# Reading the expert numbers of four pairs of slots at once, in layer 1's experts

## The chip, the cores and the metric

One core of one Trainium2 chip runs the whole program. The metric is device time in microseconds (us), the median of the runs. The core has five engines with queues of their own: TensorE (PE; its weight loads are listed as PEld), VectorE (DVE), ScalarE (ACT), GpSimd (POOL) and SyncE (SP).
## The reference, cut to what matters

Two transformer layers over 4096 tokens of width 256. The change lies in layer 1's mixture of experts, where each token goes to 2 of 8 experts:

```python
scores, idx = jax.lax.top_k(logits, K)                    # K = 2 of E = 8
p1 = einsum('bsh,eoh->bseo', nf, mlp1_weight) + mlp1_bias # H 256 -> 2 x 256
g = jnp.minimum(p1[..., 0::2], LIMIT)
lin = jnp.clip(p1[..., 1::2], -LIMIT, LIMIT)
act = g * jax.nn.sigmoid(ALPHA * g) * (lin + 1.0)
p2 = einsum('bsei,ehi->bseh', act, mlp2_weight) + mlp2_bias
```

## The kernel before

An earlier stage sorts the tokens by expert into 72 slots of 128 rows, each slot belonging to one expert. Which one is a number that only the run knows: it stands in the tile `eid`, one int32 for each slot. `experts1` (L994) works through the slots in 36 pairs. Its loops are unrolled, so each engine's queue is a fixed list, in which pairs overlap.

TensorE's queue is written by `body(n, u)` (L1284): for each n it does `layer1(n + 1)`, `turn_x(n + 2)`, `layer2(n - 1)`, `turn_a(n)`. `turn_x` transposes a pair's rows (4 small matmuls, L1236). `layer1` reads the pair's two expert numbers, then does six matmuls whose weights lie at an address computed from them (L1247, and L1249 for the bias), into the one buffer `psP`. `turn_a` transposes the activations of a pair, split into three bfloat16 parts (12 matmuls, L1260); it waits for POOL's third part. `layer2` does 14 matmuls with the second weights (L1272, L1274). The numbers read in `layer1(n)` stay in registers until `layer2(n)`.

The reading is done by `experts(n)` (L1224). It becomes, on PE's sequencer, one TENSOR_LOAD that fills the registers, and for each number read two instructions, FUSED_REGOPS and SEQ_ASSERT, which test that it lies between 0 and 7.

The other engines do this for each pair n:

- VectorE, `activate`: `g` (L1137) and `lin` (L1138) out of `psP`; the product with the sigmoid, `gl` (L1141); `r1` (L1144); part 0 (L1146); the remainder `r2` (L1147).
- ScalarE, in the order that its `body` (L1202) sets: `copy_x` of a pair ahead (L1170), `sigmoid` (L1175), `copy_y` (L1191), `copy_a` (L1184), and `second` (L1179), which makes part 1 from `r2`.
- POOL: `third` (L1094) makes part 2, then two indirect DMAs give rows back.

So one pair's way is: `layer1`, VectorE's `g`, ScalarE's sigmoid, `gl` to `r2`, ScalarE's `second`, POOL's `third`, `turn_a`, ScalarE's `copy_a`, `layer2`.

Of the kernel before, what the change touches and what calls it, by code (L numbers as in the profile page):

```python
# [49 lines left out]
NE = 8  # L50
# [940 lines left out]
        core.end_phase()  # L991

def experts1(core, T):  # L994

# [2 lines left out]
    nc = core.nc  # L999
    with ExitStack() as st:  # L1000
# [58 lines left out]
        def over_pairs(eng, lo, hi, body):  # L1059

            for n in range(lo, hi):
                body(n, n % 2)

        def uses(n, u):

            return 8 * (n - u)

        with nc.Block() as block:
            @block.sync
            def _(sp):  # L1070
                sp.dma_start(b1h[:, :], T.mb1_dram.partition_broadcast(P)).then_inc(tab_in, 16)
                for u in range(2):
                    sp.dma_start(xs[u][:, :, :], xd[u]).then_inc(x_in[u], 16)
                sp.dma_start(bk[:, :], T.back_dram.rearrange("(s p) o -> s (p o)", p=P)).then_inc(bk_in, 16)
                sp.dma_start(w2[:, :, :, :], T.m2_dram.rearrange("e (k p) d -> p e k d", p=P)).then_inc(tab2_in, 16)
                sp.dma_start(b2h[:, :], T.mb2_dram.partition_broadcast(P)).then_inc(tab2_in, 16)

                def load(n, u):
                    sp.wait_ge(x_turned, n + 1)
                    sp.dma_start(xs[u][:, :, :], pair_of(xd, n)).then_inc(x_in[u], 16)  # L1080

                over_pairs(sp, 2, NP, load)
                load(NP, 0)
                sp.wait_ge(x_in[0], uses(NP, 0) + 16)
# [129 lines left out]
            @block.tensor  # L1214
            def _(pe):
                pe.sem_inc(x_turned, 2)
                pe.sem_inc(hidden, 2)
                pe.sem_inc(a_turned, 2)
                pe.sem_inc(result, 1)
                pe.wait_ge(T.m1_in, 16)  # L1220
                pe.wait_ge(tab_in, 16)
                pe.wait_ge(row_ok, 2)

                def experts(n):  # L1224

                    _, values = nc.values_load_multi_w_load_instructions(
                        T.eid[0:1, bass.ds(2 * n, 2)], engines=[mybir.EngineType.PE], min_val=0, max_val=NE - 1)
                    return values

                def turn_x(n, u):  # L1230
                    pe.wait_ge(x_in[u], uses(n, u) + 16)
                    pe.wait_ge(xT_ready, n + 1)
                    for s in range(2):
                        for k in range(KD):
                            c = (s * KD + k) * P
                            t = pe.transpose(psX[u][:, c:c + P], xs[u][:, s, k * P:k * P + P], T.idb[:, :])  # L1236
                    t.then_inc(x_turned, 1)

                chosen = {}

                def layer1(n, u):
                    es = chosen[n] = experts(n)
                    pe.wait_ge(xT_ready, n + 3)
                    pe.wait_ge(clipped, n + 1)
                    for s, e in enumerate(es):
                        for k in range(KD):
                            pe.matmul(psP[:, s * W:s * W + W], xT[u][:, s, k, :],  # L1247
                                      w1f[:, bass.ds(e * (KD * W) + k * W, W)], start=(k == 0), stop=False)
                        m = pe.matmul(psP[:, s * W:s * W + W], row[:, :], b1h[:, bass.ds(e * W, W)],  # L1249
                                      start=False, stop=True)  # L1250
                    m.then_inc(hidden, 1)

                def turn_a(n, u):
                    pe.wait_ge(split, n + 1)
                    pe.wait_ge(aT_ready, n + 1)
                    for s in range(2):
                        for a in range(NPT):
                            for k in range(KF):
                                c = s * 1024 + a * F1 + k * P
                                t = pe.transpose(psA[:, c:c + P], parts[u][:, a, s, k * P:k * P + P], T.idb[:, :])  # L1260
                    t.then_inc(a_turned, 1)

                def layer2(n, u):
                    es = chosen.pop(n)
                    pe.wait_ge(aT_ready, n + 2)
                    pe.wait_ge(y_ready, n + 1)
                    for s, e in enumerate(es):
                        dst = psY[u][:, s * D:s * D + D]
                        for a in range(NPT):
                            for k in range(KF):  # L1270
                                c = a * F1 + k * P
                                pe.matmul(dst, aT[:, s, c:c + P], w2f[:, bass.ds(e * (KF * D) + k * D, D)],  # L1272
                                          start=(a == 0 and k == 0), stop=False)
                        m = pe.matmul(dst, row[:, :], b2h[:, bass.ds(e * D, D)], start=False, stop=True)  # L1274
                    m.then_inc(result, 1)

                turn_x(0, 0)
                layer1(0, 0)
                turn_x(1, 1)
                layer1(1, 1)  # L1280
                turn_x(2, 0)
                turn_a(0, 0)

                def body(n, u):  # L1284
                    layer1(n + 1, 1 - u)
                    turn_x(n + 2, u)
                    layer2(n - 1, 1 - u)
                    turn_a(n, u)

                pe.wait_ge(tab2_in, 32)  # L1290
                body(1, 1)
                pe.wait_ge(bk_float, 1)
                pe.transpose(psY[1][:, 0:SLOT1], bkf[:, :], T.idf[0:SLOT1, 0:SLOT1]).then_inc(bk_turned, 1)
                pe.wait_ge(back_ok, 1)
                over_pairs(pe, 2, NP - 1, body)
                layer2(NP - 2, 0)
                turn_a(NP - 1, 1)
                layer2(NP - 1, 1)
# [777 lines left out]
def build(nc, ins, out):  # L2076
    with ExitStack() as stack:
# [46 lines left out]
        with ExitStack() as st:  # L2124
            T.nf = core.sb("nf", [P, NT, D], BF16, st)
            T.ss = core.sb("ss", [P, NT], F32, st)
            open_stacks(core, T, 1, st)
            T.X = T.rows
            norm_project(core, T, 1, x1_dram, ins["wqkv1"], T.X)
            open_values(core, T, 1, st)  # L2130
            scores_of_layer1(core, T)
            route(core, T, 1)
            attention(core, T, 1, T.rows)

            as_rows = lambda t: t[:, :, :].rearrange("p b t -> p (b t)").bitcast(F32).rearrange("p (t d) -> p t d", d=D)
            T.rows_x = [as_rows(t) for t in T.qX + T.kX]
            experts1(core, T)
            combine(core, T, 1, T.rows, x1_dram, ins["wo1"], out)
# [53 lines left out]
```

## Time and profile before

| | |
|---|---|
| median of 3 runs | 2911.99 us (2904.47 to 2916.83) |
| the profiled execution | 2911.77 us, its span 2910.1 us |
| mean granted TensorE clock over the span | 0.924 |
| busy share of the span | PE 86%, DVE 67%, ACT 60%, POOL 25% |
| layer 1's experts | from 2646.77 us (first transposes) to about 2824.5 us of the span |

The shares are means over stages with different limits. The change is in one stage of some 178 us, so the rows to read are that stage's: how long one pair takes, which wait ends last in it, and what the sequencer does between two groups of matmuls. The granted clock is 1.00 at 2.4 GHz and 0.50 at 1.2 GHz.

### The profile page before, as it was taken

The page shows a single profiled execution, that of the slowest core. Times are in us where ns is not written, and L with a number is a line of the kernel's source. Part 1 is how long each engine was busy: PE and PEld are TensorE (multiplying, and loading weights), DVE is VectorE, ACT ScalarE, POOL GpSimd, SP SyncE. Part 2 cuts the span into 40 slices and gives each one's busy share as a digit, 9 for nine tenths or more (in the row PEclk, how much of TensorE's full clock was granted, in tenths as well). Part 3 has the DMA queues.
Part 4 walks back from the last instruction along what each step waited for, and adds up shares of the span by engine and source line. Part 5 has one row for each costly group of instructions (what it writes and reads, how often), then busy time and mean ns, then how long its engine had stood idle before and what let it go on. Part 6 is the DMA issues. An engine that isn't in the chain of part 4 may idle for free. (4 is left out here: it accounts for less than half of the span.)

```text
span 2910.1 us, 53737 instructions
## 1 busy us (share of the span) xinstructions
PE 2491.3 (86%) x19303; PEld 1211.9 (42%) x19322; DVE 1950.1 (67%) x3844; ACT 1746.5 (60%) x3800; POOL 734.0 (25%) x914
## 2 busy tenths in 40 slices
PE   6768999999999989999876468787999999996865
PEld 4533333333343336666643223233333333333654
DVE  6668888888888701211476587566888878844867
ACT  2315777777777853333544415555777777785866
POOL 2244112111111210000334344454111111113760
PEclk9859999999999989999988658788999999998999
DMA  5651203403312330111445600212232032002325
GB/s 176 186 125 55 43 18 46 101 27 45 52 25 29 117 140 30 32 32 32 142 143 129 153 13 26 55 20 26 57 52 46 16 45 52 2 2 89 129 77 179
DMA packets 136781, 201.04 MB, mean 69 GB/s; under 512 B 19884, under 2 KB 106868, under 8 KB 136036
## 3 DMA queue, kind: packets, MB, share of 16 engines
q1 hardware_dynamic: 114948, 136.09, 21.0%
q0 software_dynamic: 19296, 55.53, 5.5%
q10 hardware_dynamic: 2304, 6.29, 1.3%
q8 instruction: 148, 2.42, 0.4%
q14 instruction: 85, 0.70, 0.1%
HBM read 121.88 MB, written 75.44 MB: 68 GB/s over the span
## 5 line engine op out<-in xcount | busy, mean ns | idle before, releaser
L2057 DVE TENSOR_REDUCE s_piece<-s_psM 128x1 f32<-128x512 f32 (+3 forms) x2560 | 1383.4, 602 | 327.6 <-PE s_psM L1944 209.9
L2040 ACT ACTIVATE s_pr<-s_psS 128x512 f32<-128x512 f32 (+3 forms) x1280 | 590.2, 541 | 210.2 <-PE s_psS L1973 202.2
L2040 ACT ACTIVATE w<-s_psS 128x512 f32<-128x512 f32 (+3 forms) x1280 | 589.8, 542 | 185.0 <-PE s_psS L1973 178.2
L1973 PE MATMUL s_psS<-w 64*128 64x512 bf16 (+7 forms) x2560 | 445.4, 352 | 19.9 <-DMA w<-s_rows 16.3
L1944 PE MATMUL s_psM<-s_kX,s_qX 64*128 64x512 bf16 (+3 forms) x1280 | 414.1, 373 | 34.3 <-DVEq L2047 16.1
L1944 PE MATMUL s_psM<-w 64*128 64x512 bf16 (+3 forms) x1280 | 406.0, 365 | 29.8 <-DVE s_piece L2057 15.3
L1973 PE MATMUL s_psS<-s_qX,s_kX 64*128 64x512 bf16 (+3 forms) x1280 | 352.2, 362 | 13.3 <-DMA s_qY<-s_rows 10.2
L1973 PE MATMUL s_psS<-s_qY,s_kY 34*128 34x512 bf16 (+3 forms) x1280 | 354.3, 360 | 0.0
L1991 PE MATMUL s_psV<-s_pr,s_va 128*32 128x512 f32 (+3 forms) x2560 | 312.3, 561 | 44.9 <-POOL s_pr L1863 44.9
L1991 PE MATMUL s_psV<-w,s_va 128*32 128x512 f32 (+3 forms) x2560 | 303.0, 546 | 4.7 <-POOL w L1863 4.7
L1973 PEld LDWEIGHTS s_psS<-w 34*128 34x128 bf16 (+1 forms) x2560 | 174.4, 95 | 228.6 <-ACT w L2040 128.3
L1948 PE MATMUL s_psM<-half_mask,half_id 64*128 64x128 bf16 (+1 forms) x2048 | 254.4, 210 | 0.0
L1948 PEld LDWEIGHTS s_psM<-half_mask,half_id 64*128 64x128 bf16 x2048 | 187.7, 99 | 70.2 <-issue 15.4
L933 ACT ACTIVATE e_hT<-e_psG,e_b 128x128 f32<-128x128 f32 x320 | 86.8, 382 | 179.5 <-PE e_psG L966 179.5
L1973 PEld LDWEIGHTS s_psS<-s_qX,s_kX 64*128 64x128 bf16 x1280 | 107.1, 96 | 200.2 <-ACT s_pr L2040 124.2
L1944 PEld LDWEIGHTS s_psM<-s_kX,s_qX 64*128 64x128 bf16 x1280 | 108.8, 95 | 191.4 <-DVE s_piece L2057 149.1
L1944 PEld LDWEIGHTS s_psM<-w 64*128 64x128 bf16 x1280 | 107.8, 94 | 187.3 <-DVE s_piece L2057 153.2
L1863 POOL TENSOR_SCALAR_AFFINE_SELECT w<-w 128x512 f32<-128x512 f32 x128 | 81.3, 635 | 372.7 <-ACT w L2040 372.6
L1863 POOL TENSOR_SCALAR_AFFINE_SELECT s_pr<-s_pr 128x512 f32<-128x512 f32 x128 | 81.4, 636 | 350.8 <-ACT s_pr L2040 350.5
L890 DVE COPY e_h<-e_psH 128x1024 f32<-128x1024 f32 x41 | 50.2, 1224 | 171.0 <-PE e_psH L957 171.0
L528 PE MATMUL a_psQ<-a_xT,a_w 128*128 128x512 f32 x256 | 133.4, 664 | 33.0 <-ACT a_xT L452 33.0
L1912 POOL TENSOR_TENSOR rows<-s_turned,s_rcp 128x256 f32<-128x256 f32 x64 | 39.7, 620 | 455.4 <-DVE s_rcp L2070 452.1
(208 smaller groups left out, 3259.4 us busy)
## 6 DMA issues: line engine op xcount, KB each, us to landing
w<-qk SPq DMA_DIRECT2D x168, 128.0 KB, 8.9
w<-in_w POOLq DMA_DIRECT2D x16, 1024.0 KB, 15.2
qk<-a_sp SPq DMA_DIRECT2D x32, 384.0 KB, 3.1
qk<-a_sp SPq DMA_DIRECT2D x96, 128.0 KB, 2.4
e_xs<-sorted SPq DMA_DIRECT2D x79, 128.0 KB, 2.1
v<-a_vs SPq DMA_DIRECT2D x32, 256.0 KB, 3.1
s_raw<-v SPq DMA_DIRECT2D x16, 512.0 KB, 3.4
s_qX<-qk SPq DMA_DIRECT2D x56, 128.0 KB, 5.7
```

The costliest lines, as they stand in the source:

```text
L528: m = pe.matmul(psQ[n % NQ][:, :], w[:, k, blk * P:blk * P + P], xT[c % 2][:, k, :], start=(k == 0), stop=(k == KD - 1))
L890: dve.tensor_copy(h[:, :], psH[:, :]).then_inc(h_ready, 1)
L933: r = act.activation(hT[:, f * P:f * P + P], psG[:, f * P:f * P + P], ACT.Relu, bias=b1[:, bass.ds(e * FC + f, 1)])
L1863: pool.affine_select(block_, block_, [[0, HG], [1, P]], ALU.is_ge, fill, 0, -1)\
L1912: pool.tensor_tensor(dst, view[:, :, :, 0:DH], bc(rcp[c % 2][:, :, :], 3, DH), ALU.mult)\
L1944: x = pe.matmul(bank[:, 0:w], qX[par][side, h // 2, i * P:i * P + P], kX[par][side, h // 2, kc * CH:kc * CH + w], start=True, stop=(kc < c))
L1948: x = pe.matmul(bank[:, w - P + 64 * (part ^ h % 2):w], T.half_id[side, part, :], T.half_mask[side, part, 64 * (part ^ h % 2):P], start=False,
L1973: x = pe.matmul(psS[slot % RS][:, a:CH], kk[par][rows_, h // 2, j * P:j * P + P], qq[par][rows_, h // 2, c * CH + a:c * CH + CH], start=op ...
L1991: x = pe.matmul(psV[32 * h:32 * h + 32, a:CH], va[par][:, j, h, :], pr[:, (HG * g + h) % NPB, a:CH], start=(j == 0), stop=(j == CT * c + C ...
L2040: act.activation(pr[:, (HG * g + h) % NPB, a:CH], psS[slot % RS][:, a:CH], ACT.Exp, scale=float(DH) ** -0.5).then_inc(exped, plan.fills_s( ...
L2057: dve.tensor_reduce(piece[c % 2][:, i4, h, kc:kc + 1], psM[slot % RM][:, 0:w], AX.X, ALU.max, negate=True).then_inc(reduced, plan.fills_m( ...
```

## The change

`experts(n)` is still called for each pair. Only where n is a multiple of four does it load, and then it loads eight numbers, for the pairs n to n + 3, and keeps them as register values; the other calls hand out what is there. With 36 pairs the loads stand at the pairs 0, 4, 8, ..., 32.

```diff
+PAIRS_LOADED = 4
+
+
 def experts1(core, T):
...
                 pe.wait_ge(tab_in, 16)
                 pe.wait_ge(row_ok, 2)
 
+                numbers = {}
+
                 def experts(n):
 
-                    _, values = nc.values_load_multi_w_load_instructions(
-                        T.eid[0:1, bass.ds(2 * n, 2)], engines=[mybir.EngineType.PE], min_val=0, max_val=NE - 1)
-                    return values
+                    if n % PAIRS_LOADED == 0:
+                        _, values = nc.values_load_multi_w_load_instructions(
+                            T.eid[0:1, bass.ds(2 * n, 2 * PAIRS_LOADED)], engines=[mybir.EngineType.PE],
+                            min_val=0, max_val=NE - 1)
+                        for i in range(PAIRS_LOADED):
+                            numbers[n + i] = values[2 * i:2 * i + 2]
+                    return numbers.pop(n)
```

Over the whole program PE's queue holds 27 TENSOR_LOADs fewer (30 in place of 57). The tests of the numbers are as many as before, and the queues of the other engines are the same. From here on the lines of the changed kernel are numbered 3 to 9 higher.

On PE's queue this stands between the transposes of one pair (e_psA) and the first matmuls of `layer1` two pairs later (e_psP), where the later pair is a multiple of four. Before:

```order
L1260 MATMUL e_psA<-idb,e_parts 128x128 x12
L1226 TENSOR_LOAD eid
L1226 ISA x4
L1247 ISA
L1247 MATMUL e_psP<-nf,e_xT 128x512
L1247 ISA
L1247 MATMUL e_psP<-nf,e_xT 128x512
```

And in the changed kernel, at the same place:

```order
L1269 MATMUL e_psA<-idb,e_parts 128x128 x12
L1232 TENSOR_LOAD eid
L1232 ISA x16
L1256 ISA
L1256 MATMUL e_psP<-nf,e_xT 128x512
L1256 ISA
L1256 MATMUL e_psP<-nf,e_xT 128x512
```

The load and the tests stand where they stood; the tests are 16 in place of 4 (two instructions for each of eight numbers). At the other three pairs of a group the queue of before reads as in the first piece, and the queue of the changed kernel, again between e_psA and e_psP, reads:

```order
L1269 MATMUL e_psA<-idb,e_parts 128x128 x12
L1256 ISA
L1256 MATMUL e_psP<-nf,e_xT 128x512
L1256 ISA
L1256 MATMUL e_psP<-nf,e_xT 128x512
L1258 ISA
L1258 MATMUL e_psP<-e_b1h,e_row 128x512
```

There nothing is left between them but the address computation (L1256 ISA), which both kernels have.

## Rows read from the trace of the kernel before

**Rows 1.** Busy time by engine in the steady part of the stage (granted clock behind POOL)

```profile
2712.00:2816.00 104.00, 88.71 (x835) 67.88 (x845) 88.55 (x140) 87.66 (x118) 80.78 (x70) 1.00 0.25 89
```

**Rows 2.** VectorE's last operation of a pair, L1147, 2711 to 2819 us

```profile
L1147 DVE TENSOR_TENSOR e_r<-e_r,e_parts x25: 691/692/693, 2711.0 to 2817.9; 128x512 f32<-128x512 f32 x25
```

**Rows 3.** Who waited for whom in the stage: total us, times, longest

```profile
DVE e_g L1137 <- PE e_psP L1249: 35.7, 34, 16.6
PEld e_psP L1247 <- issue: 33.5, 41, 5.1
```

**Rows 4.** Pairs 10 to 12 in order of time (start, duration, engine)

```profile
2706.67 0.69 DVE L1147 TENSOR_TENSOR e_r<-e_r,e_parts 128x512 f32<-128x512 f32 x1
...
2707.39 0.62 ACT L1179 CAST e_parts<-e_r 128x512 bf16<-128x512 f32 x1 [0.17 <-DVE e_r L1147]
...
2707.72 0.69 DVE L1137 TENSOR_SCALAR e_g<-e_psP 128x512 f32<-128x512 f32 x1 [0.36 <-PE e_psP L1249]
...
2707.94 0.59 ACT L1170 COPY e_xT<-e_psX 128x512 bf16<-128x512 bf16 x1
2708.10 1.16 POOL L1094 TENSOR_TENSOR e_parts<-e_r,e_parts 128x512 bf16<-128x512 f32 x1 [0.53 <-ACT e_parts L1179]
...
2708.45 0.63 ACT L1175 ACTIVATE e_sg<-e_g 128x512 f32<-128x512 f32 x1
...
2709.11 0.69 DVE L1141 TENSOR_TENSOR e_gl<-e_g,e_sg 128x512 f32<-128x512 f32 x1
...
2709.31 0.67 PEld L1260 LDWEIGHTS e_psA<-idb,e_parts 128*128 128x128 bf16 x12 [0.15 <-POOL e_parts L1094]
...
2710.76 0.23 PEld L1247 LDWEIGHTS e_psP<-nf,e_xT 128*128 128x128 bf16 x2 [0.78 <-issue]
...
2711.02 0.69 DVE L1147 TENSOR_TENSOR e_r<-e_r,e_parts 128x512 f32<-128x512 f32 x1
...
2712.27 0.69 DVE L1137 TENSOR_SCALAR e_g<-e_psP 128x512 f32<-128x512 f32 x1 [0.56 <-PE e_psP L1249]
```

**Rows 5.** The read of pair 12 on PE's sequencer: count, ns min/median/max, first and last start

```profile
L1226 PEldq FUSED_REGOPS  x2: 151/151/151, 2710.0 to 2710.3; - x2
L1226 PEldq SEQ_ASSERT  x2: 18/18/18, 2710.2 to 2710.5; - x2
L1226 PEldq TENSOR_LOAD <-eid x1: 548/548/548, 2709.4 to 2709.4; - x1
```

**Rows 6.** All loads of two numbers, and layer 0's loads of one number

```profile
L1226 PEldq TENSOR_LOAD <-eid x36: 531/543/558, 2646.8 to 2811.7; - x36
...
L952 PEldq TENSOR_LOAD <-eid x41: 296/300/494, 1068.8 to 1401.9; - x41
```

**Rows 7.** The stage's first pair, in order of time

```profile
2648.22 0.23 PEld L1247 LDWEIGHTS e_psP<-nf,e_xT 128*128 128x128 bf16 x2 [1.11 <-issue]
...
2651.01 0.69 DVE L1137 TENSOR_SCALAR e_g<-e_psP 128x512 f32<-128x512 f32 x1 [16.65 <-PE e_psP L1249]
```

**Rows 8.** PE's first matmul after three gaps, the gap in brackets

```profile
1514.51 1.22 PE L528 MATMUL a_psQ<-a_xT,a_w 128*128 128x512 f32 x1 [4.38 <-ACT a_xT L452]
...
1568.74 0.70 PE L528 MATMUL a_psQ<-a_xT,a_w 128*128 128x512 f32 x1 [3.70 <-ACT a_xT L452]
...
2365.87 0.60 PE L1973 MATMUL s_psS<-s_qX,s_kX 64*128 64x512 bf16 x1 [3.15 <-DMA s_qY<-s_rows]
```

**Rows 9.** Busy time and clock: the stage's start, and after these gaps

```profile
2646.00:2656.00 10.00, 3.35 (x13) 1.67 (x14) 3.93 (x7) 2.19 (x4) 0.27 (x1) 0.50 0.60 188
2366.00:2372.00 6.00, 6.00 (x35) 1.98 (x33) 3.76 (x7) 3.23 (x6) 0.00 (x0) 0.50 0.01 3
1514.00:1519.00 5.00, 4.49 (x6) 1.89 (x7) 2.98 (x7) 2.11 (x4) 2.70 (x3) 0.50 0.34 93
1569.00:1574.00 5.00, 5.00 (x16) 2.70 (x15) 2.97 (x6) 1.35 (x3) 3.46 (x3) 1.00 0.38 104
```

## The prediction

> **What bounds the kernel now.** The stage of layer 1's experts is what matters, so I read its windows first. In its steady part no engine is full: of 104.00 us PE is busy 88.71, DVE 88.55, ACT 87.66, POOL 80.78, at a granted clock of 1.00 [rows 1]. So it is bound by a ring of waits, not by an engine. One pair takes (2817.9 - 2711.0) / 24 = 4.454 us, from VectorE's last operation of a pair to the next pair's [rows 2].
>
> The waits name two candidates: VectorE's first operation of a pair waits for `layer1`, 35.7 us in all, of which 16.6 are the stage's start, and the weight load of `layer1` waits for "issue", that is for nothing but its own sequencer, 33.5 us [rows 3]. The rows in order of time show two rings [rows 4].
>
> The first goes round in two pairs. `r2` starts at 2706.67; ScalarE's cast 2707.39; POOL's `third` 2708.10, ending 2709.26; the transposes of `turn_a` 2709.31; then the read, and the weight load of `layer1` at 2710.76; VectorE's `g` at 2712.27. From `g` to `r2` it is 2711.02 - 2707.72 = 3.30, so the next `r2` of this ring is at 2715.57: 8.90 us for two pairs, 4.45 for one. That is the measured pace.
>
> The second goes round in one pair and leaves PE out. `r2` 2706.67, cast 2707.39, then in ScalarE's order `copy_x` 2707.94 and sigmoid 2708.45, VectorE's `gl` 2709.11, `r2` 2711.02: 4.35 us. `gl` waits for the sigmoid, and the sigmoid stands behind the cast of the pair before, so an earlier `layer1` doesn't shorten this ring.
>
> The read itself: the sequencer starts the load at 2709.4, just after POOL's end (the transposes are handed on at once), and it takes 0.548; two tests of a number follow; the weight load comes at 2710.76 [rows 4, 5]. PE's weight loads of the transposes end at 2709.98, so PE stands idle for 0.78 us, the bracket of that row.
>
> **The change, part by part.** *At 27 of 36 pairs the read goes.* The weight load of `layer1` can follow the transposes directly, 0.78 us earlier. The first ring falls to 8.90 - 0.78 = 8.12, or 4.06 a pair. But the second ring now binds: 4.35. Of 0.78 us only 4.45 - 4.35 = 0.10 is gained at a pair; the rest becomes VectorE's wait for the sigmoid.
>
> *At 9 pairs eight numbers are read.* The tests: from the load's end at 2709.95 to the weight load is 0.81 us, of which 0.26 lies behind the last test's start at 2710.5; 0.55 is left for two numbers, 0.28 each. Six more numbers cost 6 x 0.28 = 1.68. The load itself: one number takes 0.300, two take 0.543 [rows 6], so 0.243 for each further number, and six more cost 1.46. Together the read grows by 3.14 us, from 1.36 to some 4.5. A load of eight is in no row. From below, it could cost what a load of two does: growth 1.68. From above, eight single loads, 8 x 0.300 - 0.543 = 1.86, and 0.30 for a test (the row starts, rounded, are 0.3 apart): growth 3.66. I take 3.14, since the two lengths that the trace has lie on a line that gives it.
>
> The Trainium skill, "Runtime: NRT & Kernel Launch", section on instruction fetch mechanics, says that loading registers costs about 200 ns each, in bulk too. By that page the eight would take 1.6 us, an estimate, and the read would grow by 2.7; the trace's two lengths agree in kind, at 243 ns.
>
> What is queued behind the read: `layer1`, `turn_x`, `layer2` and the next `turn_a` on PE; VectorE waits for the first of them. In the first ring the read pair's `r2` comes 8.90 + 3.14 after the `r2` two pairs back, and the pair between took 4.35, so it follows that one after 7.69 us. A group of four takes 7.69 + 3 x 4.35 = 20.74 against 4 x 4.454 = 17.82: 2.92 longer. Nothing hides this: the reads of a group are one block in front of one pair, where before each was mostly under the 4.35 that ring two needs anyway. Eight groups, 4 to 32, give 23.4. The read of pair 0 stands at the stage's start, where the pairs run one after the other, so it costs its 3.14; nothing is counted back for pairs 1 to 3. Sum without the clock: 23.4 + 3.1 = 26.5 us.
>
> *The clock.* At a long read PE now idles 0.78 + 3.14 = 3.9 us. Of three gaps of that size that began at a clock of 1.00 and are shown, 4.38, 3.70 and 3.15 us, two were followed by a clock of 0.50 (1514 to 1519, and 2366 to 2372 at full PE work) and one by 1.00 [rows 8, 9]. At 0.50 the way from the first weight load of `layer1` to `g` takes 2651.01 - 2648.22 = 2.79 us [rows 7, 9] in place of 2712.27 - 2710.76 = 1.51: 1.28 more, all on the path. The pair after it: PE's own work for a pair, from the weight load of `layer1` to the end of the transposes, is about 3.6 at full clock (an estimate: 4.45 less the bracket 0.78). If the clock stays low for some 3.5 us, the next `layer1` comes at 3.6 + 1.75 = 5.35, its `g` at 6.86, and VectorE is free at 2.79 + 3.30 + 0.69 = 6.78: nothing more is lost. If it stays low for 6 us, as after 2366, `layer1` comes at 6.6 and `g` at 8.1; its `r2` is then at 11.4 where the second ring would give 6.09 + 4.35 = 10.44: 1.0 more. I take 0.5. So 1.78 at a read where the clock falls. Pair 0 has it already. At two in three to all of the eight, say six: 10.7 us.
>
> Sum: 26.5 + 10.7 = 37.2. The profiled execution took 2911.77 us, 0.2 under the median of the runs, so it stands for them: 2911.8 + 37.2 = 2949.
>
> *Registers.* Eight numbers and two older pairs are held at once; the changed queue shows no instruction added for it.
>
> **The rivals.** *The clock holds.* PE works until just before the gap and at once behind it, as at 1569, where the clock stayed at 1.00. Then 26.5: 2938. Against it are the two other gaps.
>
> *A load is a fixed price.* The eight come in the time of the two, 0.55, and only the tests grow, by 1.68. A group is then 4.55 + 1.68 + 13.05 = 19.28, 1.46 longer; with pair 0, 8 x 1.46 + 1.7 = 13.4: 2925, and 2936 if the clock falls as above. For it: nine loads in place of 36 would spread a fixed part. Against it: one number took 0.300 and not the time of two [rows 6]. The Trainium skill speaks for it: its page "DMA: Bandwidth & Descriptors", section on latency and other measured facts, gives a load a floor of about 600 ns and says that the compiler unrolls four times to spread it. The trace's 300 ns for one number is under that floor.
>
> *The clock stays low over a group.* At half clock PE needs 2 x 3.6 = 7.2 a pair, above both rings. Three more pairs at 7.2 - 4.35 = 2.85, eight times, is 68 on top: above 3010. For it: the stage began at 0.50 with PE busy a third. Against it: PE has full work behind a read, and at the same start the clock came back.
>
> *Not slower: the long read is hidden.* If the sequencer came to the load some 3 us before POOL's end, beside the matmuls of `layer2`, the read would keep its 1.36 of exposure. Group: 4.55 + 13.05 = 17.60, 0.22 less than before; eight of them, -1.8 us: 2910, no change. It decides where the exposed growth is under 0.22 us. Against it: the load starts at 2709.4, 0.1 behind POOL's end and not earlier, so the sequencer seems to halt at the semaphore that the transposes wait for. Even then the second ring keeps it from being faster by 0.5%.
>
> **How the numbers follow.** Forecast 0.62; clock holds 0.17; fixed price 0.12; low over the group 0.05; hidden 0.04. 2949. The range goes from the fixed price without the clock, 2924, to the upper price with the clock falling at all eight and 1.0 behind it: 3.66 + 8 x 3.44 + 8 x 2.28 = 49.4, so 2962; it leaves out the last two cases and some of the edges. About 0.5% (14.6 us) is what a measurement of this kernel can tell from no change, given runs that spread over 0.4%. Over it on the slow side are the forecast, the held clock, the low clock and a part of the fixed price: 0.88. Within it the rest of the fixed price and most of the hidden read: 0.09. Faster: 0.03, for what I have not seen.
>
> **What the profile will show.** Nine loads of about 2.0 us (0.55 if the price is fixed) and 72 tests of unchanged length. Before `layer1`, nine idle times of PE near 3.9 us, and none for "issue" at the other pairs. VectorE's `r2` at a pace of 4.35 in three pairs, and 7.7 (clock held) or 9.0 (clock fell) in the fourth. Behind most of the reads a clock of 0.50. ACT's and POOL's own durations as before. I would be wrong if the load's length is not linear, if the three short pairs run under 4.35 (the sigmoid then is not what holds `gl`), or if PE's clock takes another course behind the gap.

## The result and the profile after

The changed kernel is slower: 2924.93 us median of 8 runs (2920.42 to 2930.93) beside 2912.05 us of 8 runs of before on the same chip (2892.39 to 2916.83). The ratio over all these runs is 1.0062, with a 95% interval of [1.0041, 1.0083], which is 12 to 24 us (the quotient of the two medians alone is 1.0044). I had said 2949, which is 1.0128 of 2911.8, with a range from 2924 to 2962. The direction was right; the size was less than half of what I said, near the range's lower end.

The profiled execution took 2920.42 us (span 2918.7, mean granted clock 0.922). Its span is only 8.6 us above that of before, but single spans don't compare well here: what lies outside the stage is the same code, and took 2910.1 - 178.0 = 2732.1 us in before and 2918.7 - 199.0 = 2719.7 us in after. So I compare the stage itself, by one measure for every run: from the first weight load of `turn_x` to the end of the stage's last matmul. By it the stage took 177.97 us before (2646.77 to 2824.74) and 198.99 us after (2634.41 to 2833.40): **21.0 us longer**, within the 12 to 24 of the timed runs. (The expectations below speak of 178.6 and 199.6, with an end somewhat later.)

VectorE's `r2` (now L1150), the last 25 of the 36 as in [rows 2]:

```profile
L1150 DVE TENSOR_TENSOR e_r<-e_r,e_parts x25: 691/693/694, 2704.5 to 2826.5; 128x512 f32<-128x512 f32 x25
```

That is (2826.5 - 2704.5) / 24 = 5.083 us a pair, where it was 4.455. The same windows of the steady part as [rows 1] show no engine with more to do, but every engine with fewer instructions done in 104 us, and a clock under 1:

```profile
2706.00:2810.00 104.00, 87.95 (x731) 59.19 (x732) 75.46 (x121) 73.62 (x100) 68.27 (x63) 0.94 0.23 78
```

The waits of the stage, to be read beside [rows 3]:

```profile
DVE e_g L1140 <- PE e_psP L1258: 47.7, 12, 18.6
PEld e_psP L1256 <- issue: 34.7, 27, 5.1
```

The sum of "issue" ahead of `layer1` is as before (34.7 against 33.5), though 27 reads are gone: 23.3 us of the 34.7 now lie in the nine gaps behind the reads, 2.39 to 2.94 us each, where 36 reads shared the time before. Of the rest, 7.0 us are two waits at the stage's start that both kernels have (5.14 and 1.86). VectorE's waits for `layer1` went from 34 to 12, with 12 us more in all. The reads themselves, all of the stage and those of pair 20 (to be read beside [rows 5, 6]):

```profile
L1232 PEldq FUSED_REGOPS  x72: 146/146/157, 2635.1 to 2806.7; - x72
L1232 PEldq SEQ_ASSERT  x72: 18/18/26, 2635.3 to 2806.9; - x72
L1232 PEldq TENSOR_LOAD <-eid x9: 587/592/613, 2634.5 to 2804.0; - x9
```

```profile
L1232 PEldq FUSED_REGOPS  x8: 146/146/151, 2743.6 to 2745.8; - x8
L1232 PEldq SEQ_ASSERT  x8: 18/18/18, 2743.8 to 2746.0; - x8
L1232 PEldq TENSOR_LOAD <-eid x1: 590/590/590, 2743.0 to 2743.0; - x1
```

A load of eight numbers takes 0.592 us, not 2.0. The tests are a row of eight, one each (2745.8 - 2743.6) / 7 = 0.31 us in these rounded starts, and they are now the longer part. In order of time, pairs 18 to 21:

```profile
2737.36 1.15 POOL L1097 TENSOR_TENSOR e_parts<-e_r,e_parts 128x512 bf16<-128x512 f32 x1 [0.53 <-ACT e_parts L1182]
...
2738.32 0.74 DVE L1144 TENSOR_TENSOR e_gl<-e_g,e_sg 128x512 f32<-128x512 f32 x1 [0.50 <-ACT e_sg L1178]
2738.56 0.67 PEld L1269 LDWEIGHTS e_psA<-idb,e_parts 128*128 128x128 bf16 x12 [0.46 <-POOL e_parts L1097]
2739.19 0.15 PEld L1256 LDWEIGHTS e_psP<-nf,e_xT 128*128 128x128 bf16 x2
...
2740.28 0.69 DVE L1150 TENSOR_TENSOR e_r<-e_r,e_parts 128x512 f32<-128x512 f32 x1
...
2742.91 0.67 PEld L1269 LDWEIGHTS e_psA<-idb,e_parts 128*128 128x128 bf16 x12 [0.47 <-POOL e_parts L1097]
...
2744.63 0.69 DVE L1150 TENSOR_TENSOR e_r<-e_r,e_parts 128x512 f32<-128x512 f32 x1
...
2746.25 0.23 PEld L1256 LDWEIGHTS e_psP<-nf,e_xT 128*128 128x128 bf16 x2 [2.67 <-issue]
2746.26 1.03 PE L1256 MATMUL e_psP<-nf,e_xT 128*128 x2 [2.50 <-issue]
...
2752.52 0.69 DVE L1150 TENSOR_TENSOR e_r<-e_r,e_parts 128x512 f32<-128x512 f32 x1
```

Pair 19 has no read: its `layer1` (2739.19) follows the transposes of POOL's last pair at once, and its `r2` comes 4.35 after the one before. Pair 20 reads: the same transposes at 2742.91, then 2.67 us without a weight load (2.50 without a matmul), then `layer1`, and `r2` 7.89 after the one before. (My first section says that the engine does nothing while its sequencer works. That is too strong: the load starts at 2743.0, and the weight loads of the transposes, handed on before, run until 2743.58.) Wherever an idle time of PE ahead of `layer1` is given below, it is that of its weight loads; at these reads that of its matmuls is some 0.17 us shorter. The clock of the two microseconds that begin with `layer1` at the eight reads of pairs 4 to 32 (columns as in [rows 1]; the granted clock is the number behind POOL's):

```profile
2665.03:2667.03 2.00, 2.00 (x15) 1.32 (x16) 0.49 (x1) 0.27 (x1) 1.84 (x2) 1.00 0.16 66
2685.30:2687.30 2.00, 1.99 (x5) 0.81 (x6) 0.00 (x0) 0.00 (x0) 1.81 (x3) 0.50 0.99 264
2706.00:2708.00 2.00, 1.99 (x15) 1.32 (x16) 0.49 (x1) 0.27 (x1) 1.84 (x2) 1.00 0.11 45
2725.36:2727.36 2.00, 2.00 (x6) 0.80 (x7) 0.00 (x0) 0.00 (x0) 1.84 (x2) 0.54 0.15 61
2746.25:2748.25 2.00, 1.99 (x5) 0.81 (x6) 0.00 (x0) 0.00 (x0) 1.84 (x2) 0.50 0.13 43
2767.05:2769.05 2.00, 1.99 (x5) 0.81 (x6) 0.00 (x0) 0.00 (x0) 1.84 (x2) 0.50 0.16 66
2787.77:2789.77 2.00, 1.99 (x15) 1.32 (x16) 0.49 (x1) 0.27 (x1) 1.84 (x2) 1.00 0.16 64
2807.19:2809.19 2.00, 2.00 (x6) 0.85 (x7) 0.00 (x0) 0.00 (x0) 1.84 (x2) 0.56 0.11 45
```

PE is busy for the whole two microseconds in every row, but does 5 or 6 matmuls where the clock fell and 15 where it held. It fell at five of the eight. The steps between `r2` show it: 6.30 to 6.36 us at the pairs 4, 12 and 28, 7.57 to 7.89 at 8, 16, 20, 24 and 32, and 4.35 at nearly all the others (4.82 and 4.83 at the pairs 6 and 7, as before the change).

### The profile page after: what moved, and what is told of

Same layout as the page of the kernel before. It is cut to its first block and busy times, and to the rows that moved or that the text cites. A ratio compares the mean times of both kernels' runs of the same rounds, so it can differ in the third digit from the quotient of the medians.

```text
span 2918.7 us, 53728 instructions
## 1 busy us (share of the span) xinstructions
PE 2506.0 (86%) x19321; PEld 1214.1 (42%) x19322; DVE 1947.9 (67%) x3844; ACT 1744.9 (60%) x3800; POOL 729.3 (25%) x914
## 5 line engine op out<-in xcount | busy, mean ns | idle before, releaser
L1957 PEld LDWEIGHTS s_psM<-half_mask,half_id 64*128 64x128 bf16 x2048 | 187.2, 98 | 68.3 <-issue 12.7
L933 ACT ACTIVATE e_hT<-e_psG,e_b 128x128 f32<-128x128 f32 x320 | 87.1, 383 | 178.6 <-PE e_psG L966 178.6
L976 PE MATMUL e_psY<-w,e_hT 128*128 x640 | 148.5, 385 | 3.2 <-issue 2.1
```

The source lines that it names most:

```text
L933: r = act.activation(hT[:, f * P:f * P + P], psG[:, f * P:f * P + P], ACT.Relu, bias=b1[:, bass.ds(e * FC + f, 1)])
L976: m = pe.matmul(psY[:, 0:D], hT[:, f * P:f * P + P], w2f[:, bass.ds(e * (FC * D) + f * D, D)], start=(f == 0), stop=(f == FC - 1))
L1957: x = pe.matmul(bank[:, w - P + 64 * (part ^ h % 2):w], T.half_id[side, part, :], T.half_mask[side, part, 64 * (part ^ h % 2):P], start=False,
```

## The experiments

What had to be explained: why the stage grew by 21 us and not by 37, and why the short pairs stop at 4.35. **My theory** after the result: all steps of the sum hold but one, the price of the load, which is paid for a group of numbers and not for each; what the change costs is then the row of tests in front of one pair, and the clock behind it. **The rival** was that the load or its place costs something that its row doesn't show, and that the tests are cheap. On the ring: the prediction's theory was that the sigmoid's place behind the cast and `copy_x` sets 4.35; its rival, that something else on VectorE's way does.

All figures in one table. Stage and pace (as above, over the last 25 pairs) come from each run's profile, the ratio from its timed runs and those of before beside them on the same chip; e8 ran once, for its loads alone.

| run | stage us | pace us | loads: count, median ns | ratio to before [95%] |
|---|---|---|---|---|
| before | 177.97 | 4.455 | 36, 543 | |
| changed kernel | 198.99 | 5.083 | 9, 592 | 1.0062 [1.0041, 1.0083] |
| e1 tests at each pair | 177.35 | 4.42 | 9, 593 | 1.0003 [0.9983, 1.0023] |
| e2 groups of two pairs | 183.40 | 4.63 | 18, 332 | 1.0006 [0.9988, 1.0023] |
| e3 no tests | 175.18 | 4.35 | 9, 592 | 0.9988 [0.9976, 1.0001] |
| e4 before, sigmoid first | 179.73 | 4.46 | 36, 540 | 0.9978 [0.9960, 0.9996] |
| e5 no tests, sigmoid first | 176.59 | 4.35 | 9, 592 | 1.0004 [0.9986, 1.0023] |
| e6 before, read ahead | 177.94 | 4.41 | 36, 546 | 0.9999 [0.9981, 1.0016] |
| e7 e6, sigmoid first | 178.26 | 4.41 | 36, 544 | 1.0011 [0.9994, 1.0027] |
| e9 e3, half of `third` | 170.81 | 4.30 | 9, 589 | 0.9980 [0.9959, 1.0001] |
| e10 e9, sigmoid first | 162.37 | 3.99 | 9, 592 | 0.9958 [0.9937, 0.9979] |
| e11 load from an odd slot | 216.67 | 5.60 | 9, 2029 | 1.0135 [1.0104, 1.0166] |
| e12 changed kernel again | 201.80 | 5.08 | 9, 592 | 1.0081 [1.0048, 1.0115] |

The ratios of e3 and e4 differ from 1 by 1 and 2 thousandths, which these intervals hardly tell from nothing; the stage lengths tell more. e4's ratio can't come from the stage, which was longer than before's.

**e1, the tests spread again.** The load of eight stays; each pair tests its own two numbers.

```diff
-                            T.eid[...], engines=[...], min_val=0, max_val=NE - 1)
+                            T.eid[...], engines=[...])
...
-                    return numbers.pop(n)
+                    return [nc.s_assert_within(e, 0, NE - 1) for e in numbers.pop(n)]
```

> The changed kernel, but the tests of a pair's two numbers stand at that pair; only the load of eight is made once for four pairs. Theory 1 (the tests, bunched in front of one pair, are the loss; the load of eight costs about what a load of two does): the pair with the load has a read of 0.59 + 0.56 + 0.26 = 1.4 us, as before, and takes 4.6 us; the others take 4.35. A group of four 17.65 us against 17.82: the stage 177 us (before 178.6, changed kernel 199.6), the time that of before within noise, no fall of the clock. Rival (one block in front of one pair is the loss, whatever is in it; the load counts): the load pair stays above 6 us and the stage near 195.

The whole loss is gone: 198.99 to 177.35 us. From pair 10 on the pairs with a load take 4.58 to 4.68, the others 4.35, and the clock doesn't fall in the steady part. The number of instructions is that of the changed kernel. So the loss was where the tests stand, not what they are.

```profile
L1150 DVE TENSOR_TENSOR e_r<-e_r,e_parts x25: 691/693/693, 2695.5 to 2801.5; 128x512 f32<-128x512 f32 x25
```

**e2, groups of two pairs**: `PAIRS_LOADED = 2`, so loads of four numbers, with the tests of four numbers (eight instructions) in a row.

> The changed kernel with four numbers in a load (two pairs). Theory 1: a load of four takes 0.55 to 0.59 us, the tests grow by 2 x 0.28 = 0.56; the pair with the load takes 5.15 us, the other 4.35; a group of two 9.50 against 8.91, 17 times, and 0.6 at the start: the stage 189 us, the time 10 us above before. The idle of TensorE is then 1.4 us and the clock holds. Rival (the clock's falls are the loss, not the tests): without falls the stage is within 3 us of before. Rival (a load costs 0.24 us for each further number): the load takes 1.03 us and the stage is 198.

```profile
L1232 PEldq TENSOR_LOAD <-eid x18: 327/332/352, 2641.0 to 2806.6; - x18
```

Four numbers take 0.332 us, less than two (0.543 in [rows 6]): the price is not a line through one and two. PE's idle time ahead of `layer1` is 1.11 to 1.17 us at the reads of the steady part, and the clock stood at 1.00 behind every one of them. From pair 10 on the pairs with a load take 4.88 to 4.94, the others 4.35; the stage is 5.4 us longer than before. Theory 1 had said 5.15 and a stage of 189, since it still priced the load at 0.55 or more; with 0.332 its pair is 4.55 - 0.21 + 0.56 = 4.90. So the rival of the falls is out: the clock held, and the two more tests in a row cost time all the same.

**e3, no tests**: the load of eight of the changed kernel, its numbers not tested.

> The changed kernel without the tests of the numbers (the load of eight stays). Theory 1: the read is 0.59 + 0.3 = 0.9 us in one pair of four and gone in three; ring two holds all pairs at 4.35: the stage 178.6 - 35 x 0.10 = 175 us, the time 3 us under before, no fall of the clock. Rival (the first ring alone sets the pace, ring two is no bound): pairs at 4.06 to 4.2 and the stage near 167.

From pair 10 on all pairs take 4.35, and the stage 175.18 us, 2.8 less than before. That is the gain that the removed reads can give against the second ring (36 x 0.10 = 3.6), and no more.

**e4, e5, the sigmoid ahead of `copy_x`**: on before and on e3, in ScalarE's order.

```diff
+                    sigmoid(n + 1)
                     copy_x(n + 2, u)
-                    sigmoid(n + 1)
```

> The kernel before, with ScalarE's sigmoid of a pair put ahead of copy_x, so that the second ring loses 0.5 us (3.85 a pair). Theory 1 (before, the first ring with the read in it binds, at 4.45): the pace stays 4.45 and the stage within 2 us of 178.6. Rival (ring two binds before as well): the pace falls under 4.3 and the stage under 173.

> Eight numbers in a load and no tests, as in the run without tests, and ScalarE's sigmoid ahead of copy_x. Theory 1 (ring two, with the sigmoid behind cast and copy_x, is what holds the short pairs at 4.35): ring one without a read, 8.12 / 2 = 4.06, binds instead, with 0.2 to 0.3 more at the pair with the load; the pace of pairs 11 to 35 is 4.1 to 4.15, the stage 166 to 168 us (the pairs that POOL holds at 4.83 keep that), the time some 10 us under before. Rival (something else, VectorE's own chain or POOL, holds the pairs at 4.35): the pace stays 4.35 and the stage at 175.

e4 came as its theory 1 said: with the read still in the first ring, the sigmoid's place changes nothing in the pace (4.46). Its stage is longer by 1.8 us for two steps near the start (4.75 and 5.64 at the pairs 3 and 4, in place of 4.41 and 4.54), where the clock was 0.50.

e5 is a miss that mattered: the sigmoid ended 0.4 us earlier, and the pace stayed at 4.35. One pair of it in order of time:

```profile
2742.06 0.69 DVE L1150 TENSOR_TENSOR e_r<-e_r,e_parts 128x512 f32<-128x512 f32 x1
...
2743.39 0.63 ACT L1178 ACTIVATE e_sg<-e_g 128x512 f32<-128x512 f32 x1
2743.49 1.15 POOL L1097 TENSOR_TENSOR e_parts<-e_r,e_parts 128x512 bf16<-128x512 f32 x1 [0.52 <-ACT e_parts L1182]
...
2744.05 1.14 DVE L1144 TENSOR_TENSOR e_gl<-e_g,e_sg 128x512 f32<-128x512 f32 x1
...
2745.22 0.69 DVE L1147 SCALAR_TENSOR_TENSOR e_r<-e_lin,e_gl 128x512 f32<-128x512 f32 x1
```

`gl` starts at 2744.05 as soon as the sigmoid allows, but takes 1.14 us in place of 0.69 [rows 4], and ends at 2745.19, 0.55 behind POOL's `third` (2743.49 + 1.15 = 2744.64). So what was won on ScalarE was lost on VectorE, beside `third`. `gl` had started, so no semaphore held it: the engines hinder each other in another way too than my first section says.

**e6, e7, the read placed ahead of `turn_a`** (on before: two numbers, with tests; e7 with e4's edit too), where the sequencer could do it before it comes to the semaphore of POOL's `third`.

```diff
-                    es = chosen[n] = experts(n)
+                    es = chosen[n] = chosen.pop(n, None) or experts(n)
...
                     layer2(n - 1, 1 - u)
+                    if n + 2 < NP:
+                        chosen[n + 2] = experts(n + 2)
                     turn_a(n, u)
```

> The kernel before, two numbers and their tests for each pair, but the read stands ahead of turn_a, where the sequencer waits for POOL in any case. Theory 1 (a read costs only where it stands in ring one): the read of 1.1 us fits before POOL's end, ring one is 8.1 and ring two holds 4.35: the stage 175 us, as without tests. Rival (the sequencer's time counts wherever the read stands): the pace stays at 4.45 and the stage at 178.

> Both: the read of two numbers with its tests ahead of turn_a, and the sigmoid ahead of copy_x. Theory 1: neither ring has what held it; the pace of pairs 11 to 35 is 4.06 to 4.1 and the stage 166 us, with all tests kept; the time some 10 us under before. Rival (the sequencer's time counts wherever it stands): pace above 4.3.

Both missed. The pace went to 4.41, not 4.35, so a part of each read still shows, and e7, which should have come to about 4.1, is at 4.41 as well: there `gl` takes 1.06 us and ends 0.55 behind `third`'s end, as in e5. e6's stage is no shorter than before's (177.94 against 177.97): 0.9 us was lost behind the last `r2`, where the granted clock was 0.50 (2821.6 to 2823.6). The last 0.06 of e6's pace stands in its trace, here at one pair:

```profile
L1226 PEldq SEQ_ASSERT  x2: 18/18/18, 2725.8 to 2726.0; - x2
L1226 PEldq TENSOR_LOAD <-eid x1: 551/551/551, 2724.9 to 2724.9; - x1
```

```profile
2724.71 1.16 POOL L1094 TENSOR_TENSOR e_parts<-e_r,e_parts 128x512 bf16<-128x512 f32 x1 [0.66 <-ACT e_parts L1179]
...
2726.20 0.69 PEld L1260 LDWEIGHTS e_psA<-idb,e_parts 128*128 128x128 bf16 x12 [0.53 <-POOL e_parts L1094]
...
2727.10 1.44 ACT L1184 COPY e_aT<-e_psA 128x1536 bf16<-128x1536 bf16 x1 [0.52 <-PE e_psA L1260]
...
2727.64 0.69 DVE L1147 TENSOR_TENSOR e_r<-e_r,e_parts 128x512 f32<-128x512 f32 x1
...
2728.43 0.62 ACT L1179 CAST e_parts<-e_r 128x512 bf16<-128x512 f32 x1
```

The sequencer comes to the load only 0.9 us before `third` ends (2725.87), and the last test starts 0.2 behind that end. So the transposes start 0.33 behind it, not 0.05 as in [rows 4]; `copy_a` comes later by as much, and the next cast, which stands behind it on ScalarE, starts 0.79 behind `r2`, in place of 0.72 in [rows 4]. Over the pairs 11 to 34 that distance is 0.78 on average: the 0.06. POOL's `third` follows the cast and the end of `gl` follows `third`, which is why e7 has the same pace.

**e8, loads of many lengths** (13 loads, with tests, put ahead of the stage's first `turn_x`), each such as this, with another stretch of slots:

```python
nc.values_load_multi_w_load_instructions(T.eid[0:1, 1:9], engines=[mybir.EngineType.PE], min_val=0, max_val=NE - 1)
```

> The kernel before with thirteen loads more (each with its tests) on TensorE's sequencer at the start of the stage: 1, 2, 3, 4, 5, 6, 8, 12 and 16 numbers from the first slot on, 2, 4 and 8 from the second slot on, and 4 from the third; the times of the loads alone are of interest. So far one takes 0.300, two 0.544, four 0.332, eight 0.592. Theory A (a load goes in steps of four numbers, what is left over one by one, at 0.27 to 0.30 a step): three 0.8, five 0.6, six 0.85, twelve 0.87, sixteen 1.15, whatever the first slot. Theory B (steps of sixteen bytes that must begin at a multiple of sixteen): four from the second or third slot take 0.55 or more. Theory C (a length that isn't a multiple of four has a fixed extra 0.2): three and five near 0.55 to 0.6.

| numbers | 1 | 2 | 3 | 4 | 5 | 6 | 8 | 12 | 16 |
|---|---|---|---|---|---|---|---|---|---|
| from the first slot, ns | 315 | 557 | 763 | 343 | 620 | 832 | 594 | 857 | 1105 |
| from the second slot, ns | | 543 | | 1010 | | | 1937 | | |
| from the third slot, ns | | | | 998 | | | | | |

Four of these rows of the trace (four, eight and sixteen numbers from the first slot, and eight from the second), each from its own line:

```profile
L1280 PEldq TENSOR_LOAD <-eid x1: 343/343/343, 2641.8 to 2641.8; - x1
```

```profile
L1283 PEldq TENSOR_LOAD <-eid x1: 594/594/594, 2648.1 to 2648.1; - x1
```

```profile
L1285 PEldq TENSOR_LOAD <-eid x1: 1105/1105/1105, 2655.3 to 2655.3; - x1
```

```profile
L1289 PEldq TENSOR_LOAD <-eid x1: 1937/1937/1937, 2666.6 to 2666.6; - x1
```

From the first slot a load goes in steps of four numbers at 0.25 to 0.34 us each, and what is left over (one, two or three) costs some 0.2 to 0.3 each. From the second or the third slot every number is paid alone. So theory A's lengths hold from the first slot (three 0.76, twelve 0.86), B's condition on the start holds beside them, and C, which had three and five near 0.55 to 0.6, fails at three. So 2.0 us for eight is a real price, of another place; the starts tried are the first three slots only.

**e9, e10, half of `third`**: e3, but POOL makes the third part for the first slot of a pair only, and that of the second stays zero, so a part of the computation is left out; e10 with e4's edit too.

```diff
-                    pool.tensor_tensor(parts[u][:, 2], r2[u][:, :, :], parts[u][:, 1], ALU.subtract)\
+                    pool.tensor_tensor(parts[u][:, 2, 0], r2[u][:, 0, :], parts[u][:, 1, 0], ALU.subtract)\
```

> The kernel with eight numbers in a load and no tests, where POOL's third works on the first slot of a pair only (the second slot's third part is left at zero: this work is left out), so it should take 0.6 us in place of 1.16. Theory 2 (two things hold the short pairs at 4.35, nearly alike: gl can't run beside POOL's third, and the sigmoid stands behind cast and copy_x): the sigmoid still lets gl start only 2.39 us after the r2 of the pair before; the pace is 4.30. Rival (POOL's third alone holds it): under 4.1. Rival (neither): 4.35.

> The same (third on half of a pair, the rest left out) and the sigmoid ahead of copy_x. Theory 2: both holds are gone; gl starts about 2.0 us after the r2 of the pair before and takes 0.7; the pace is 3.9 to 4.0, the stage 162 to 166 us. Rival (POOL's third doesn't hold gl; VectorE's own chain or ScalarE does): the pace stays 4.35.

Both came as expected. e9's `r2`, the last 25:

```profile
L1152 DVE TENSOR_TENSOR e_r<-e_r,e_parts x25: 691/693/693, 2705.4 to 2808.7; 128x512 f32<-128x512 f32 x25
```

With the shorter `third` alone the pace is 4.30, with the sigmoid first alone (e5) 4.35, with both 3.99. In e10:

```profile
2739.28 0.69 DVE L1152 TENSOR_TENSOR e_r<-e_r,e_parts 128x512 f32<-128x512 f32 x1
...
2740.71 0.67 POOL L1099 TENSOR_TENSOR e_parts<-e_r,e_parts 128x256 bf16<-128x256 f32 x1 [0.53 <-ACT e_parts L1184]
...
2741.35 0.69 DVE L1146 TENSOR_TENSOR e_gl<-e_g,e_sg 128x512 f32<-128x512 f32 x1
...
2743.26 0.69 DVE L1152 TENSOR_TENSOR e_r<-e_r,e_parts 128x512 f32<-128x512 f32 x1
```

`third` ends at 2741.38, `gl` begins 0.03 before that and takes 0.69 again, and `r2` follows after 3.98. So two things hold the second ring at nearly the same length: ScalarE's order at 4.30, and `third` beside `gl` at 4.35.

**e11, the load begun at an odd slot**: the changed kernel, with a first load of nine numbers and then eight from slot 9, 17 and so on; the numbers are handed out as before.

```diff
-                            T.eid[0:1, bass.ds(2 * n, 2 * PAIRS_LOADED)], ...
+                            T.eid[0:1, bass.ds(2 * n + (n > 0), 2 * PAIRS_LOADED + (n == 0))], ...
```

> The changed kernel, but each load of eight begins at an odd slot (the first one takes nine numbers), which in the run with the thirteen loads took 1.94 us in place of 0.59. So the load has the length that the prediction gave it. Theory 1: a pair with the load takes 4.55 + 1.40 + 1.68 = 7.6 us where the clock holds and 8.9 to 9.9 where it falls, the others 4.35; the stage 203 us with no fall and 213 to 218 with falls at six to all of eight; the time 25 to 40 us above before. Rival (the load's length is hidden, only the tests count): the stage stays at 199.

```profile
L1232 PEldq TENSOR_LOAD <-eid x9: 877/2029/2059, 2637.8 to 2823.9; - x9
```

This gives the sum its missing term back: the load of eight now takes the 2.0 us that I had assumed. The stage grows by 216.67 - 177.97 = 38.7 us. My sum, with a first load that takes 0.88 in place of 2.0 and with the clock falling at all eight, as it did here, is 26.5 - 1.1 + 8 x 1.78 = 39.6. PE's idle time ahead of `layer1` is 3.89 to 4.14 us at the eight, where the sum had 3.9, and these pairs take 8.23 to 9.27 where it had 7.7 to 9.0. The pairs behind them take 4.35 to 5.42, on average 0.5 over the 4.35, as the sum had it. One of those windows:

```profile
2716.26:2718.26 2.00, 1.99 (x5) 0.81 (x6) 0.00 (x0) 0.00 (x0) 1.68 (x2) 0.50 0.16 66
```

**e12, the changed kernel once more**, unchanged.

> The changed kernel once more, beside the others on one chip. Theory 1: stage 197 to 201 us; pairs with the load 6.3 us where the clock holds and 7.6 to 7.9 where it falls, at four to seven of eight; the time 18 to 21 us above before.

The stage took 201.80 us, 23.8 more than before; the clock fell at six of the eight reads (all but those of the pairs 16 and 32), and the ratio, 1.0081 [1.0048, 1.0115], agrees with the first. That is a little over the expected 201; where it came from is told with the sum below.

## Why the direction was right and the size was not

**The load: the step that failed.** I had reckoned: "one number takes 0.300, two take 0.543 [rows 6], so 0.243 for each further number, and six more cost 1.46". The measured growth is 0.592 - 0.543 = 0.05 us. I laid a line through one and two numbers, and both are left-overs under the first step of four. Nine times 1.46 - 0.05 is 12.7 us too much. That the load's length is not linear I had named as a sign of being wrong. My bound from below, and the rival that a load is a fixed price, put this growth at nothing, which is nearly so; with the clock falling that rival gave 2936, +24, the nearest of all the cases to the stage's 21.0. (The timed ratio, some +18 us, lies between it and its form without the clock, 2925.) By the Trainium skill, "Runtime: NRT & Kernel Launch", section on instruction fetch mechanics, eight would take 1.6 us (an estimate, 200 ns each): the trace's 0.592, of a load from a tile in SBUF, disagrees.

**The tests: right.** 0.28 us each, 1.68 for six more. A held load pair should take 4.55 + 0.05 + 1.68 = 6.28 and takes 6.30 to 6.36; PE's idle time should be 0.78 + 0.05 + 1.68 = 2.51 and is 2.53 to 2.67 from pair 8 on (2.39 at pair 4). e1 shows that this row of tests, and the clock that follows, is the whole loss.

**The clock: right in kind, fewer falls.** I counted six of eight at 1.78 (1.28 on the path and 0.5 behind): five fell, at 7.57 to 7.89 against 6.30 to 6.36, 7.68 against 6.32 on average, so 1.36 each, and the pairs behind them stood at 4.35 to 4.51, so of the 0.5 little came. That the gap would be 3.9 us was wrong with the load, but 2.4 to 2.7 was followed by the same fall. In e12 six fell, in e11, at 3.9 to 4.1 us, all eight; behind e2's 1.1 none in the steady part. My share of six in eight came from the three gaps of [rows 8]; the trace of before has nine gaps of 3.1 to 4.4 us between PE's matmuls that began at 1.00, and the clock fell in or behind eight of them. With gaps as long as I forecast, all eight fall (e11); that five and six fell behind shorter ones is near my six by luck.

**The second ring: the right number for an incomplete reason.** Three short pairs at 4.35 is what came, and "Of 0.78 us only 4.45 - 4.35 = 0.10 is gained at a pair" holds (e3). But I said that `gl` waits for the sigmoid, which stands behind the cast and `copy_x`, and nothing else. That order alone gives 4.30 (e9); POOL's `third` beside `gl` alone gives 4.35 (e5), so it is `third` that binds, by 0.05, and only with both out of the way does the pace fall to 3.99 (e10). By my reason e5 had to gain; it didn't. The changed kernel shows it itself: at the pairs 18 to 21 above, `gl` takes 0.74 in place of 0.69 and ends 0.55 behind `third`'s end (2739.06 against 2738.51).

**Pair 0: 3.14 forecast, 1.83 measured**: `layer1`'s idle time there went from 1.11 [rows 7] to 2.94 us. The load's 0.05 and the tests' 1.68 are 1.73 of it, so the error is the same mistake.

**The sum with what was measured**: eight groups at 4.55 + 1.73 + 3 x 4.35 - 4 x 4.455 = 1.51, and pair 0's 1.8, make 13.9; five falls at 1.36 make 6.8; 20.7 in all, against 21.0. For e12, with six falls, it is 22.1 against 23.8. Of the 1.7 between, 1.5 lie behind the last `r2`: there it is 8.33 us to the stage's end, in place of 6.80 before, and the clock was 0.50:

```profile
2835.20:2838.20 3.00, 3.00 (x14) 1.79 (x13) 0.00 (x0) 0.00 (x0) 1.92 (x2) 0.50 0.31 119
```

From the forecast's 37.2, then, 12.7 went with the load and about 3.9 with the clock (10.7 - 6.8). Two small slips of the prediction change nothing: by its own sum the range's upper end is 2961 and not 2962, and its lower end, 2924, stands as 2925 where that rival is priced.

What stays open: why the clock fell at some of these gaps and held at others of the same length (2.53 at pair 8 and pair 24, where it fell, and 2.54 at pair 28, where it held).

## What to carry to other kernels

Work on an engine's sequencer that is gathered from several rounds into one is not made cheaper by fewer loads: here each round had hidden most of its share under another bound, and the gathered block stands in front of one round, all on the path. Look first at how little the next bound lets you win where work goes away: here 0.10 us a pair. Never extend a line through two lengths of an operation to a third four times as long: measure it, at the start address that it will have. And where a term decides the sum, give the rival that turns only on that term the weight that your bounds give it.

## What the runs showed of the hardware

- A register load is paid by fours, not by single numbers, only from a start that allows it: eight numbers took 0.59 us from the first slot and 1.94 from the second, three took 0.76 and four 0.34. Of the starts 0, 1 and 2 only the first allowed it, and so did every eighth slot of the changed kernel and every fourth of e2.
- VectorE's product `gl`, which reads two float32 tiles in SBUF, made hardly any progress while POOL's subtraction ran: 1.14 us in place of 0.69, ending 0.55 behind POOL's end at whichever time it started (e5, e7). Over all fourteen traces this holds for every one of the 277 `gl` that began 0.15 to 1.07 us before POOL's end: 0.54 to 0.56 behind it. The Trainium skill, "SBUF — State Buffer", section "Terms", has VectorE and GpSimd share a port pair that one holds for its whole instruction while the other is blocked; these rows agree, but for 0.14 us: 0.55 is left behind POOL's end and not the whole 0.69.
- A gap of 2.4 to 2.7 us between PE's weight loads (2.2 to 2.5 between its matmuls), with PE busy before and behind it, was followed by a granted clock of 0.50 at 5 and 6 of 8 places in two executions of one kernel, at which of them differing between the two.
